# Two more buffers for the last transposed probabilities, and another order of the DMA queue around them

## The edit

The last eight tiles' transposed probabilities go to five buffers instead of three, two of them in adjacency tiles that are no longer read; a fifth place for split probabilities is added in the same way. In SyncE's order, the transpose of tile 247 goes ahead of that of x1 and tile 248 ahead of the last adjacency store and transpose; unit 0 is loaded after four of the last eight transposes, and units 1 and 2 behind the last of them (before: units 0, 1, 2 and 3 behind the second, fourth, sixth and eighth). The three early loads of y come one step sooner.

```diff
-TAIL_BUFFERS = (2, 0, 1) * 2 + (2, 0) + (3, 1, 2, 0) * 2
+TAIL_BUFFERS = (2, 0, 1) * 2 + (2, 0) + (3, 1, 2, 4, 0, 3, 1, 2)
+PT_LAST = (3, 4, 2, 0, 1) * 2
...
+def pt_buffers():
+    buffers, before, counts, uses = [], [], [], {}
+    for e in range(NS):
+        b = e % PT if e < TAIL else PT_LAST[e - TAIL]
+        uses.setdefault(b, []).append(e)
+        buffers.append(b)
+        before.append(uses[b][-2] if len(uses[b]) > 1 else None)
+        counts.append(len(uses[b]))
+    return buffers, before, counts
...
-        p_places = psp + [gT[:, i, :] for i in range(2)]
+        p_places = psp + [gT[:, i, :] for i in range(2)] + [adj_in[:, 10, :].bitcast(F16)]
...
-        pT = [tsp[:, 4 + i, :].rearrange("p (b n) -> p b n", n=P) for i in range(PT)]
+        pT = [tsp[:, 4 + i, :] for i in range(PT)] + [adj_in[:, 12 - i, :].bitcast(F16) for i in range(2)]
+        pT = [place.rearrange("p (b n) -> p b n", n=P) for place in pT]
+        pt_buffer, pt_before, pt_count = pt_buffers()
...
             def transpose_p(e):
                 sp.wait_ge(a_p, e + 1)
                 sp.wait_ge(v_p, e + 1)
-                if e >= PT:
-                    sp.wait_ge(p_pv, e - PT + 1)
-                sp.dma_start_transpose(pT[e % PT], p_split(e)).then_inc(d_pt[e % PT], 16)
+                if pt_before[e] is not None:
+                    sp.wait_ge(p_pv, pt_before[e] + 1)
+                elif e >= TAIL:
+                    sp.wait_ge(v_al, TAIL - 1)
+                sp.dma_start_transpose(pT[pt_buffer[e]], p_split(e)).then_inc(d_pt[pt_buffer[e]], 16)
...
                     sp.wait_ge(v_al, TAIL)
+                    if slot == KB + 2:
+                        sp.wait_ge(p_pv, NS)
...
                 if s == NS:
+                    transpose_p(TAIL - 1)
                     transpose_x1(NT - 3)
-                    transpose_p(TAIL - 1)
+                    transpose_p(TAIL)
...
-                if 0 <= s - (NS - Y_EARLY) < Y_EARLY:
-                    load_y(s - (NS - Y_EARLY))
+                if NS - Y_EARLY <= s + 1 < NS:
+                    load_y(s + 1 - (NS - Y_EARLY))
...
             for i in range(KB):
-                transpose_p(TAIL + i)
+                if i:
+                    transpose_p(TAIL + i)
                 if i == 1:
                     store_at(TAIL - 1)
                 if i == 3:
+                    load_first_unit(0)
+                if i == 5:
                     store_x1(NT - 2)
-                if i == 6:
-                    sp.wait_ge(p_x1, 1)
-                    sp.wait_ge(d_x1, 16 * (NT - 1))
-                    sp.dma_start(xr[:, :], x[P * (NT - 1):P * NT, :]).then_inc(d_xr, 16)
-                if i % 2:
-                    load_first_unit(i // 2)
-            for kb in range(KB // 2, KB):
+            load_first_unit(1)
+            load_first_unit(2)
+            sp.wait_ge(p_x1, 1)
+            sp.wait_ge(d_x1, 16 * (NT - 1))
+            sp.dma_start(xr[:, :], x[P * (NT - 1):P * NT, :]).then_inc(d_xr, 16)
+            for kb in range(3, KB):
                 load_first_unit(kb)
```

More of the change, by code:

```diff
@@ L303, in gnn_program @@
         d_adj = [sem(f"d_adj{i}") for i in range(AR)]
-        d_pt = [sem(f"d_pt{i}") for i in range(PT)]
+        d_pt = [sem(f"d_pt{i}") for i in range(PT + 2)]
         d_at = [sem(f"d_at{i}") for i in range(2)]
@@ L655, in attend @@
                 r, kb = divmod(e, KB)
-                pe.wait_ge(d_pt[e % PT], 16 * (e // PT + 1))
+                pe.wait_ge(d_pt[pt_buffer[e]], 16 * pt_count[e])
                 if e == 0:
@@ L662, in attend @@
                 for j in range(TW):
-                    ah, al = pT[e % PT][:, j, :], pT[e % PT][:, TW + j, :]
+                    ah, al = pT[pt_buffer[e]][:, j, :], pT[pt_buffer[e]][:, TW + j, :]
                     vh, vl = v_hl[:, TW * kb + j, 0, :], v_hl[:, TW * kb + j, 1, :]
@@ L927, in exponentials @@
                     act.wait_ge(d_gout[0], 16 * TW * NT // XG // 2)
+                elif before is None and p_buffer[e] == 4:
+                    act.wait_ge(v_al, TAIL - 3)
                 elif before is None:
@@ L930, in exponentials @@
                 else:
-                    act.wait_ge(d_pt[before % PT], 16 * (before // PT + 1))
+                    act.wait_ge(d_pt[pt_buffer[before]], 16 * pt_count[before])
                 act.wait_ge(a_exp, e + 1)
```

## The computation

```python
# x: 4096 x 512, adj: 4096 x 4096, float32
# layer 0: attention with adj as a bias, residual, layer norm
q, k, v = x @ Wq.T + bq, x @ Wk.T + bk, x @ Wv.T + bv
a = q @ k.T * scale + adj + adj
x = layernorm(x + softmax(a) @ v)
# layer 1: two graph convolutions, residual, layer norm
h = relu(adj @ (x @ W1) + b1)              # W1: 512 x 128
x = layernorm(x + adj @ (h @ W2) + b2)     # W2: 128 x 512
```

## Baseline

| | |
|---|---|
| time, median of 3 | 1909.84 us (1909.74 to 1910.84) |
| the profiled execution | 1910.21 us, span 1908.4 us |
| TensorE busy | 1897.2 us (99%), 9273 matmuls |
| VectorE, ScalarE, GpSimd busy | 57%, 45%, 6% |
| chain of waits, TensorE's share | 96% |
| TensorE busy, 1510 to 1520 us | 8.79 of 10.00 us |
| TensorE busy, 1530 to 1545 us | 13.91 of 15.00 us |
| TensorE busy, 1545 to 1570 us | 25.00 of 25.00 us, DMA 384 GB/s |

### Profiler output for the unedited kernel

How to read it: one execution, slowest core, us unless ns; L and a number is a source line. 1 busy time by engine, 2 the same in 40 slices (tenths; PEclk the granted TensorE clock), 3 DMA queues, 4 the chain that set the end, 5 groups by cost and what they waited for, 6 DMA issues and landing times.

```text
span 1908.4 us, 26546 instructions
## 1 busy us (share of the span) xinstructions
PE 1897.2 (99%) x9273; PEld 889.7 (47%) x9273; DVE 1082.2 (57%) x2107; ACT 859.9 (45%) x1838; POOL 115.6 (6%) x210
## 2 busy tenths in 40 slices
PE   9999999999999999999999999999999999999998
PEld 4444444444444444444444444444444444444446
DVE  7786666666666666666666666666666620001334
ACT  5654555555555455555555555555545511010112
POOL 0000000000000000000000000000000000002434
PEclk9999999999999999999999999999999999999999
DMA  7665599999999999999999999999999999979996
GB/s 236 162 140 121 129 231 223 231 225 231 226 223 228 223 232 229 227 224 226 217 234 228 231 223 227 228 221 229 224 227 231 222 345 386 386 294 355 395 394 244
DMA packets 798903, 463.21 MB, mean 243 GB/s; under 512 B 644656, under 2 KB 652592, under 8 KB 798768
## 3 DMA queue, kind: packets, MB, share of 16 engines
q1 hardware_dynamic: 790704, 447.51, 93.1%
q10 hardware_dynamic: 8064, 14.00, 2.0%
HBM read 220.99 MB, written 92.01 MB: 164 GB/s over the span
## 4 chain that ended last, share of the span: by engine, by line
PE 96%; DMA 2%; DVE 1%; issue 0%; ACT 0%; SPq 0%; POOL 0%; POOLq 0%; ACTq 0%; DVEq 0%
PE bank L554 15%; PE bank L555 15%; PE bank L556 15%; PE bank L666 11%; PE bank L668 11%; PE bank L667 11%; PE bank L791 5%; PE bank L790 5%; PE bank L789 5%; DMA tsp<-gT 1%; DMA tsp<-tsp 0%; DMA adj_in<-in_L_gnn_Wk 0%; PE bank L753 0%; PE bank L750 0%; PE bank L749 0%; PE bank L811 0%
## 5 line engine op out<-in xcount | busy, mean ns | idle before, releaser
L933 ACT ACTIVATE tsp<-ring,sc 128x512 f16<-128x512 f32 x249 | 180.3, 724 | 598.0 <-DMA tsp<-tsp 597.3
L1315 DVE SCALAR_TENSOR_TENSOR ring<-bank,sc,adj_in 128x512 f32<-128x512 f32 x256 | 192.1, 750 | 397.9 <-PE bank L556 392.7
L666 PE MATMUL bank<-xv,tsp 128*128 128x512 f16 x1024 | 388.1, 379 | 2.3 <-DMA tsp<-gT 2.3
L554 PE MATMUL bank<-xT,gT 128*128 128x512 f16 x1024 | 388.1, 379 | 0.0
L555 PE MATMUL bank<-xT,gT 128*128 128x512 f16 x1024 | 388.1, 379 | 0.0
L556 PE MATMUL bank<-xT,gT 128*128 128x512 f16 x1024 | 388.1, 379 | 0.0
L667 PE MATMUL bank<-xv,tsp 128*128 128x512 f16 x1024 | 388.1, 379 | 0.0
L668 PE MATMUL bank<-xv,tsp 128*128 128x512 f16 x1024 | 388.1, 379 | 0.0
L1134 DVE SCALAR_TENSOR_TENSOR tsp<-adj_in,s_a,tsp 128x512 f16<-128x512 f32 x248 | 184.5, 744 | 47.0 <-ACT tsp L941 46.4
L1134 DVE SCALAR_TENSOR_TENSOR tsp<-ring,sc,tsp 128x512 f16<-128x512 f32 x249 | 185.4, 745 | 2.2 <-ACT tsp L933 2.2
L923 ACT ACTIVATE ring<-ring,bias 128x512 f32<-128x512 f32 x256 | 181.5, 709 | 7.4 <-DVE bias L1332 7.4
(11 more groups left out here) (253 smaller groups left out, 2143.0 us busy)
## 6 DMA issues: line engine op xcount, KB each, us to landing
adj_in<-in_adj SPq DMA_DIRECT2D x256, 256.0 KB, 3.2
at_dram<-tsp SPq DMA_DIRECT2D x248, 256.0 KB, 3.2
xv<-at_dram SPq DMA_DIRECT2D x54, 1024.0 KB, 14.3
adj_in<-at_dram SPq DMA_DIRECT2D x29, 1024.0 KB, 14.4
xT<-at_dram SPq DMA_DIRECT2D x20, 1024.0 KB, 13.8
xv<-in_x SPq DMA_DIRECT2D x8, 1024.0 KB, 9.8
g_dram<-tsp SPq DMA_DIRECT2D x32, 256.0 KB, 4.0
gT<-g_dram SPq DMA_DIRECT2D x32, 256.0 KB, 3.6
```

The lines of the kernel that those rows point to most:

```text
L554: pe.matmul(dst, ah, bh, start=first, stop=False)
L666: pe.matmul(dst, ah, vh, start=(kb == 0 and j == 0), stop=False)
L933: act.activation(p_split(e)[:, 0:BANK], p, ACT.Copy, scale=col[f"p_up{batch(TW * kb)}"]).then_inc(a_p, 1)
L1315: dve.scalar_tensor_tensor(t, s_bank[s % S_BANKS][:, :], col[f"k_l{batch(s // KB)}{batch(TW * (s % KB))}"], adj_in[:, s % AR, :], ALU.mult ...
```

## Forecast, written ahead of the run

TensorE was taken to bound the kernel. Waits of 0.51 + 0.70 + 1.09 = 2.3 us at most, counted as 2.0, gave 1909.84 - 2.0 = 1907.8 us, 8 times in 10 between 1907.1 and 1909.6.

## Measured

Run time stayed within half a per cent, down by 0.14%.

The changed kernel takes 1907.38 us (median of 22 runs, 1907.06 to 1907.93) against 1909.84 us (median of 22 runs, 1909.46 to 1911.69): 2.46 us or 0.13% less. The ratio is 0.9986, with a 95% interval of 0.998 to 0.9992. The profiled execution took 1907.61 us, with a span of 1905.8 us against 1908.4 us.

A forecast was written before the change was run, and what follows sets the result against it.

The forecast's parts named there:

- only TensorE's idle time could be saved: Whole kernel: TensorE is busy 1897.2 of 1908.4 us at a granted clock of 1.00, so only its idle time can go.
- The feared other way: Last logits to first adjacency products: ScalarE and VectorE pace transposes, later units arrive bunched; about 1914 us, slower given 0.05.
- the waits were taken from the list at 2.3 us, of which 2.0 were counted: About 1500 to 1545 us: TensorE's listed waits for transposed probabilities sum to 2.3 us at most; 2.0 us counted as saved.
- three waits, each with a cause and a price of its own: Tiles 246, 248 and 252: waits of 0.51, 0.70 and 1.09 us, each with its cause in SyncE's DMA queue.
- both early waits: Tiles 246 and 248: waits of 0.51 and 0.70 us, to be removed by y sooner and the new tile order.
- a y load in front of tile 246 caused the first wait: Tile 246, transposed at 1507.88 behind a y load: with y a step sooner, most of the 0.51 us should go.
- five buffers and fewer unit loads bring tile 252 in time: Tile 252, issued at 1524.81: issued some microseconds sooner and landing without the unit load ahead, it loses its 1.09 us wait.
- units 1 and 2 later cost nothing: Unit loads before the convolution: units 1 and 2 load later, about 1528, still well ahead of their use after 1545.
- units 3 to 5 did start sooner: Later unit loads: units 3 to 5 even start sooner if the last transpose leaves the queue sooner; no size given.

## Afterwards

### Why the prediction was right

**The main cause.** Before, TensorE stood still between the last logits and the first convolution for transposed probabilities that had not landed; after the change it does not. From the last matmul of the logits to the first of the convolution the kernel took 42.02 us before and 39.16 us after, and from there to the last statistics it took the same 359.80 us in both. The median fell by 2.46 us, from 1909.84 to 1907.38 us. Nothing of the gain is left without the later load of the adjacency units: with that put back (and the store and load of x1's rows that moved with it), and buffers, order and y as changed, the kernel took 1910.07 us, and waits of 2.09 and 1.08 us stood in front of two tiles that were transposed right behind a unit load. It is not enough by itself: with the unit loads moved and nothing else of the change, the kernel took 1909.78 us.

**Right: only TensorE's idle time could be saved.** The prediction argued from a busy time of 1897.2 us that nothing else was to be had, and gave 1907.8 us. TensorE's busy time after is again 1897.2 us, and the measured 1907.38 us lies 0.4 us under the forecast and inside its range. The feared other way, transposes paced by ScalarE and VectorE and a new wait at the first adjacency products (about 1914 us), did not come: after the change TensorE waits neither for a transposed tile nor for a unit.

**Mis-sized: the waits were taken from the list at 2.3 us, of which 2.0 were counted.** The profile draws a matmul of 512 columns 0.38 us long, while the next one starts 0.22 us after it; idle time is counted from the drawn end. By the starts the same three gaps of the kernel before cost 0.67, 0.85 and 1.25 us, 2.77 together, near the 2.86 us by which the stage became shorter. So 2.3 us was no upper bound: the median fell by 2.46. The Trainium skill says in Perfetto Trace Analysis, under Identifying the Most-Contended Engine, that the busy share of matmuls is not a good measure of how close a kernel is to its roofline, since they are pipelined. The trace agrees: with three buffers and the rest as changed, TensorE is drawn busy in 50.00 of the 50.00 us from 1650 to 1700 and yet six matmuls there start about 0.1 us late each, 0.6 us together, as each waits for its weights.

**Wrong: three waits, each with a cause and a price of its own.** For the whole change the sum of the three came out, but partly by luck, since a fourth late tile was not in the list. With y sooner and the two tiles' new order alone, both early waits went, and the kernel took 1910.06 us, as slow as before. TensorE then came sooner to tile 250, and waited for it (0.91 us) and for tile 252 (0.93 us). In the kernel before, tile 250 had landed in the same moment in which TensorE reached it; its lateness was hidden behind the waits ahead of it. In the change it costs nothing because unit 0, moved for the sake of tile 252, no longer stands ahead of it: there tile 250 was issued at 1518.60, landed in 3.6 us and was needed at 1523.58. The prediction did not foresee that. From the other side, with the unit loads moved and nothing else, the wait at tile 252 went, but the kernel took 1909.78 us: the earlier waits stayed, and the convolution waited for its units. With one part put back the kernel was slower than the changed one by 0.75 us (y), 0.92 us (order of tiles 247 and 248), 0.72 us (buffers) and 2.69 us (unit loads); these sum to 5.1 us, twice the gain. None of these parts is worth a fixed time.

**Right: a y load in front of tile 246 caused the first wait.** With the y loads put back, tile 246 was issued 0.5 us later and took 3.8 us to land instead of 3.3, a wait of 0.58 us returned, and the kernel took 1908.13 us, 0.75 us more.

**Half right: five buffers and fewer unit loads bring tile 252 in time.** The unit loads do it. A transpose issued less than 1 us behind one took 5.4 to 7.4 us to land (6.1 and 3.8 us where it came 1.4 and 1.7 us behind), where most others in this stage took 3.1 to 3.9 us, and the next transpose, where it followed at once, held the queue for 2.9 to 3.3 us instead of 1.24. How far the shared DMA engines and how far the held queue cause the waits was not separated. With unit loads back and five buffers kept, tile 252 was issued at 1525.43, no sooner than the 1524.81 of the kernel before. With three buffers and the rest as changed, no tile was waited for, though tile 252 landed only about 0.1 us ahead of its use. Wrong was that it would land without a unit load ahead of it: in the change, tile 252 still stands right behind unit 0 and takes 5.5 us, but it is issued at 1521.96, lands at about 1527.5 and is needed at 1529.64. The Trainium skill says in DMA: Bandwidth & Descriptors, under Queues, rings and completion order, that SyncE's DMAs use one ring on each of the 16 DMA engines, which takes them in their order; that fits a transpose which lands after the 768 KB unit issued ahead of it (with the unit loads put back the unit landed at about 1524.3 us, and the tile issued 0.5 us behind it at about 1525.5).

**Right in the outcome, with less room than it said: units 1 and 2 later cost nothing.** In the change they are issued at 1530.64, 11.3 us ahead of the convolution, not at the estimated 1528, and nothing was lost; units 3 to 5 did start sooner (unit 3 at 1533.02 instead of 1537.02), as the last transpose was issued sooner (1529.30 instead of 1535.07). But the room is small, and the prediction gave the extra buffers no part in it. With three buffers the last transposes ended later, the units were issued 8.2 us ahead, and TensorE lost 0.80 us in the convolution in small waits for units, most of them at 1671 to 1697 us, 130 us and more behind their cause. With the unit loads moved and nothing else it was 8.2 us as well, with the same small waits; with 10.9 us (y put back) there were none. The DMA engines deliver 385 to 387 GB/s from 1545 to 1700 us both with three buffers and in the change, so a late start is not made up there. By these traces this is what the extra buffers were worth: not the wait for tile 252, but the lead of the unit loads. No run changed that lead and nothing else.

**Open.** With the old order of tiles 247 and 248 put back the kernel took 1908.30 us, 0.92 us more, but the one execution with a trace was the fastest (1907.35 us) and without the wait. Tile 248 took 3.2 us to land there, with nothing to spare; it took 3.9 us in the kernel before and 4.8 us with only the unit loads moved. A landing of that kind would bring back a wait of the missing size, but no trace shows it.

### What to carry to other kernels

A wait in the list is worth its time only if nothing behind it is just in time: compare when each later transfer lands with when it would be needed once the waits ahead are gone, and move them all together. Small transfers that an engine will soon wait for go ahead of bulk loads in one queue, and the bulk load's own lead is then checked against its use, also far behind, where the DMA engines run full. Read the cost of a stall from the starts of the matmuls around it, not from the idle time that the profile gives.

### What the runs showed of the hardware

A transpose that came next but one behind a 768 KB load, right after the one between, held SyncE's queue at its issue: 2.92 us for tile 253 in the changed kernel, 2.92 us for tile 251 with the unit loads put back and 3.00 us with y and order alone, against 1.24 us for most. With three buffers, where tile 253 was issued 3.0 us after the one between, it was 1.23 us. In these runs a bulk load thus came with a later landing of the transfer behind it and with a later issue of all that follows in the queue. And the landing time of a transpose varies without any difference in the program ahead of it: tile 248 took 3.9 us in the kernel before and 4.8 us with only the later unit loads moved.
